# Keys first in the routing stage, head weights prepared earlier, feed-forward tails joined

### Which function is being tuned?

```python
# softmax cross-attention, keys and values
kv = (x_context @ Wkv).reshape(B, Nc, 2, H, D)          # H = D = 16
k = layernorm(k, ln_g, ln_b)                             # over each head's 16 features
# feed-forward of a local layer; HID = 682
h = h @ w1 + b1                                          # 256 -> 2 * 682
a, g = jnp.split(h, 2, axis=-1)
h = a * gelu(g, approximate=False)
x = x + h @ w2 + b2
```

### Which lines change?

Three things change. The preparation of the softmax attention's weights (centring Wk and Wq by head, and scaling) moves from the routing stage's VectorE stream into the linear attention, ahead of its last body, and its five loads go ahead of the later context loads. In the routing stage the keys come first: four banks take projected keys, one bank takes projected values, the sums and logarithms have two buffers each, and the streams of ScalarE and VectorE work one block ahead. In the local layers the columns of w1 are reordered on the host, so that the 42 value columns and the 42 gate columns of the last chunk lie in one run of 106 (the gate's at row 64, zeros between), and one product makes both.

```diff
-        KVS = NT // 2
+        KVS, KS = NT // 2, 4
...
-                sp.wait_ge(k_ready.sem, k_ready.at(KVS - 1, 1))
+                sp.wait_ge(v_ready.sem, v_ready.at(KVS - 1, 1))
                 load_weights(0, [2])
...
# TensorE, routing stage
                 def project_values(n):
+                    pe.wait_ge(v_copied.sem, v_copied.at(n - 1, 1))
...
+                            mm = nc.tensor.matmul(ps_y[2][:, t * D:(t + 1) * D], ctx[c][...], wkv[:, c, D:2 * D], ...)
...
                 def project_keys(n):
                     if n % 2 == 0:
                         pe.wait_ge(ctx_in[n // 2], 16 * C)
-                    pe.wait_ge(k_scaled.sem, k_scaled.at(n - 2, 1))
+                    if n >= KS:
+                        pe.wait_ge(k_scaled.sem, k_scaled.at(n - KS, 1))
...
+                            mm = nc.tensor.matmul(ps_h[n % KS][:, t * D:(t + 1) * D], ctx[c][...], wkv[:, c, 0:D], ...)
...
-                for n in range(KVS):
-                    project_values(n)
-                pe.wait_ge(centred, 1)
-                project_keys(0)
-                project_keys(1)
+                for n in range(KS):
+                    project_keys(n)
+                project_values(0)
+                project_values(1)
                 for n in range(KVS):
                     turn_keys(n)
+                    if n + KS < KVS:
+                        project_keys(n + KS)
                     if n + 2 < KVS:
-                        project_keys(n + 2)
+                        project_values(n + 2)
...
+                pe.wait_ge(v_copied.sem, v_copied.at(KVS - 1, 1))
...
# ScalarE, routing stage
-                for n in range(KVS):
-                    copy_values(n)
-                square_keys(0)
-                deviate_keys(0)
-                square_keys(1)
-                deviate_keys(1)
-                for n in range(KVS):
-                    copy_odd_keys(n)
-                    if n + 2 < KVS:
-                        square_keys(n + 2)
-                        deviate_keys(n + 2)
+                square_keys(0)
+                square_keys(1)
+                copy_values(0)
+                deviate_keys(0)
+                for n in range(KVS):
+                    if n + 2 < KVS:
+                        square_keys(n + 2)
+                    if n + 1 < KVS:
+                        deviate_keys(n + 1)
+                        copy_values(n + 1)
+                    if n > 0:
+                        copy_odd_keys(n - 1)
+                copy_odd_keys(KVS - 1)
...
# VectorE, routing stage
-                dve.wait_ge(head["in"], 80)
-                centre_heads(wkv[:, :, 0:D]).then_inc(centred, 1)
                 dve.wait_ge(cleared, 1)
                 sum_keys(0)
-                scale_keys(0)
-                sum_keys(1)
-                scale_keys(1)
                 for n in range(KVS):
-                    copy_even_keys(n)
-                    if n + 2 < KVS:
-                        sum_keys(n + 2)
-                        scale_keys(n + 2)
-
-                then(centre_heads(wq[:]))
...
+                    if n + 1 < KVS:
+                        sum_keys(n + 1)
+                    scale_keys(n)
+                    if n > 0:
+                        copy_even_keys(n - 1)
+                copy_even_keys(KVS - 1)
...
# VectorE, linear attention
+                def prepare_heads():
+
+                    dve.wait_ge(head["in"], 80)
+                    for w in (head["wkv"][:, :, 0:D], head["wq"][:]):
+                        heads = w.rearrange("p c (h d) -> p c h d", d=D1)
+                        then(nc.vector.tensor_reduce(sums[:], heads, AX.X, ALU.add))
+                        then(nc.vector.tensor_scalar(sums[:], sums[:], 1.0 / D1, None, ALU.mult))
+                        then(nc.vector.tensor_tensor(heads, heads, spread(sums[:], D1, 3), ALU.subtract))
...
                 with dve.Fori(0, PAIRS - 1) as i:
                     body(i, last=False)
+                prepare_heads()
                 body(PAIRS - 1, last=True)
...
# TensorE, local layers
                 def hidden(unit, j):
...
-                    for n, start in ((0, HID + j * P), (1, j * P)):
+                    if j < HC - 1:
+                        parts = [(0, FULL + j * P, P), (1, j * P, P)]
+                    else:
+                        parts = [(0, 2 * FULL, GATE_ROW + HL)]
+                    for n, start, m in parts:
                         for c in range(C):
                             mm = nc.tensor.matmul(to[0:m, n * S:(n + 1) * S], w1[:, c, start:start + m], centred[:, c, :], ...)
...
# host
+    def tails_joined(w):
+
+        gap = np.zeros((*w.shape[:-1], GATE_ROW - HL), w.dtype)
+        return np.concatenate([w[..., :FULL], w[..., HID:HID + FULL], w[..., FULL:HID], gap, w[..., HID + FULL:]], axis=-1)
```

More of the change, by code:

```diff
@@ L31 @@
 HL = HID - (HC - 1) * P
+FULL = HID - HL
+GATE_ROW = 64
 EPS = 1e-5
@@ L113, in attend_linear @@
         zeros = sb("zeros", [P, D])
+        sums = sb("sums", [P, C, H1])
         ps_kv = [pb(f"ps_kv{i}") for i in range(2)]
@@ L145, in attend_linear @@
         logit_done = sig("logit_done", 1)
+        prepared = st.enter_context(nc.semaphore("a_prepared"))
         weights = [(wq, io["L0_Wq"]), (wo, io["L0_Wo"]), (wg, io["Wg"])]
@@ L168, in _ @@
                 sp.dma_start(sh["small"][:], io["small"]).then_inc(loaded, 16)
-                with sp.Fori(1, PAIRS) as i:
-                    sp.wait_ge(kv_ready.sem, kv_ready.before(i, TT))
-                    sp.dma_start(ctx[:], io["ctxT"][:, :, bass.ds(i * W, W)]).then_inc(ctx_in, 16)
                 head = sh["head_weights"]
@@ L178, in _ @@
                 sp.dma_start(head["bias"][:], spread(io["L1_bp"], P, 0)).then_inc(head["in"], 16)
+                with sp.Fori(1, PAIRS) as i:
+                    sp.wait_ge(kv_ready.sem, kv_ready.before(i, TT))
+                    sp.dma_start(ctx[:], io["ctxT"][:, :, bass.ds(i * W, W)]).then_inc(ctx_in, 16)
                 sp.wait_ge(zeroed, 1)
@@ L399, in body, with then @@
                                             spread(bg[:], TT, 1), ALU.add).then_inc(logit_done.sem, 1)
+                head = sh["head_weights"]
+                made = [0]
+                def then(op):
+                    made[0] += 1
+                    op.then_inc(prepared, 1)
+                    dve.wait_ge(prepared, made[0])
+                def prepare_heads():
[5 more added lines that the diff above has]
+                        then(nc.vector.tensor_tensor(heads, heads, spread(sums[:], D1, 3), ALU.subtract))
+                    nc.vector.tensor_scalar(head["cols"][:, 2:4], head["cols"][:, 0:2], float(D1) ** 0.5, None, ALU.mult)
+                    nc.vector.tensor_scalar(head["bias"][:], head["bias"][:], sh["tanh"][:, 2:3], None, ALU.mult)
+                    nc.vector.tensor_scalar(head["wp"][:], head["wp"][:], sh["tanh"][:, 2:3], None, ALU.mult)
                 centre(0, 0)
@@ L462, in route_and_experts @@
         head = sh["head_weights"]
-        wkv, wq, wp, cols = (head[n] for n in ("wkv", "wq", "wp", "cols"))
+        wkv, cols = head["wkv"], head["cols"]
         k_all, v_all = sh["keys"], sh["values"]
@@ L467, in route_and_experts @@
         sq = [hid[0][:].rearrange("p c n -> p (c n)")[:, n * W:(n + 1) * W] for n in range(2)]
-        sums = sb("sums", [P, C, H1])
-        ss, lg = sb("ss", [P, 2 * H1]), sb("lg", [P, 2 * H1])
+        ss, lg = [sb(f"ss{n}", [P, 2 * H1]) for n in range(2)], [sb(f"lg{n}", [P, 2 * H1]) for n in range(2)]
         rn = [sb(f"rn{n}", [P, 2 * H1]) for n in range(2)]
-        KVS = NT // 2
+        KVS, KS = NT // 2, 4
         chain, counted, picked, routed = sem("chain"), sem("counted"), sem("picked"), sem("routed")
-        slots_found, cleared, centred, prepared = sem("slots_found"), sem("cleared"), sem("centred"), sem("prepared")
+        slots_found, cleared = sem("slots_found"), sem("cleared")
         ctx_in = [sem(f"ctx_in{n}") for n in range(PAIRS)]
@@ L556, in project_values @@
                 def project_values(n):
-                    if n % 2 == 0:
-                        pe.wait_ge(ctx_in[n // 2], 16 * C)
-                    pe.wait_ge(v_copied.sem, v_copied.at(n - 2, 1))
+                    pe.wait_ge(v_copied.sem, v_copied.at(n - 1, 1))
                     for t in range(2):
                         for c in range(C):
-                            mm = nc.tensor.matmul(ps_h[n % 2][:, t * D:(t + 1) * D], ctx[c][:, (2 * n + t) * P:(2 * n + t + 1) * P],
+                            mm = nc.tensor.matmul(ps_y[2][:, t * D:(t + 1) * D], ctx[c][:, (2 * n + t) * P:(2 * n + t + 1) * P],
                                                   wkv[:, c, D:2 * D], start=(c == 0), stop=(c == C - 1))
@@ L567, in project_keys @@
                 def project_keys(n):
-                    pe.wait_ge(k_scaled.sem, k_scaled.at(n - 2, 1))
+                    if n % 2 == 0:
+                        pe.wait_ge(ctx_in[n // 2], 16 * C)
```

(54 more changed lines are left out.)

### What does the profiler show before the change?

One profiled execution on the slowest core, in us unless ns is written; L12 is line 12 of the kernel. 1 busy time (PEld: TensorE's weight loads), 2 busy tenths in 40 slices (PEclk: granted clock), 3 DMA queues, 4 the chain that ended last, 5 costly groups with the idle time before them and its releaser, 6 DMA issues.

```text
span 1424.8 us, 22818 instructions
## 1 busy us (share of the span) xinstructions
PE 1281.1 (90%) x7682; PEld 895.2 (63%) x7682; DVE 648.2 (45%) x1518; ACT 671.5 (47%) x1741; POOL 360.5 (25%) x394
## 2 busy tenths in 40 slices
PE   7996989999468888885889999999999999999987
PEld 3554778898346566653356676666766676666665
DVE  1222520101058777773464545555455545555432
ACT  3332434343146666653355555555554555454532
POOL 2000400000312231101544334433344323442310
PEclk9997999999679999997899999999999999999999
DMA  3041659999400000000000000001001000000000
GB/s 128 15 133 29 226 179 317 329 312 328 151 8 9 9 12 6 1 2 17 1 1 1 1 1 1 0 2 45 1 16 40 21 1 8 9 8 9 0 9 22
DMA packets 57807, 85.79 MB, mean 60 GB/s; under 512 B 7484, under 2 KB 45712, under 8 KB 57712
## 3 DMA queue, kind: packets, MB, share of 16 engines
q1 hardware_dynamic: 55072, 77.36, 16.3%
q0 software_dynamic: 2640, 7.21, 1.4%
HBM read 74.33 MB, written 10.22 MB: 59 GB/s over the span
## 4 chain that ended last, share of the span: by engine, by line
PE 38%; issue 10%; POOL 3%; ACT 1%; DVE 1%; POOLq 0%; ACTq 0%; DVEq 0%; PEldq 0%
PE l_bank L1532 9%; PE l_bank L1477 8%; PE l_bank L1542 6%; PE l_bank L1498 3%; PE l_ps_o L1458 3%; PE l_ps_s L1431 3%; PE l_ps_t L1445 2%; PE l_ps_t L1490 2%; POOL l_R L1812 1%; POOL l_prob L1803 1%; PE l_bank L1522 1%; PE l_bank L1516 1%; ACT l_prob L1663 0%; POOL l_R L1825 0%; ACT l_probT L1670 0%
## 5 line engine op out<-in xcount | busy, mean ns | idle before, releaser
L1803 POOL TENSOR_TENSOR l_prob<-l_prob,l_rsum 128x768 f32<-128x768 f32 x64 | 94.0, 1469 | 424.2 <-DVE l_rsum L1889 424.2
L1477 PE MATMUL l_bank<-wqkv,l_hT 128*128 128x512 f32 x384 | 190.3, 622 | 3.8 <-ACT l_hT L1650 3.8
L1532 PE MATMUL l_bank<-l_centred,w 128*128 128x256 f32 (+1 forms) x768 | 176.9, 382 | 1.4 <-ACT l_centred L1716 1.4
L1532 PEld LDWEIGHTS l_bank<-l_centred,w 128*128 128x128 f32 (+1 forms) x768 | 131.8, 178 | 33.4 <-issue 9.8
L1663 ACT ACTIVATE l_prob<-l_prob,l_peak 128x128 f32<-128x128 f32 (+1 forms) x256 | 114.1, 448 | 73.0 <-DVE l_peak L1882 72.9
L1882 DVE CUSTOM_DVE_ANT_0 l_prob<-l_ps_s,l_mask 128x128 f32<-128x128 f32 (+1 forms) x256 | 75.9, 351 | 97.3 <-PE l_ps_s L1431 97.3
L1477 PEld LDWEIGHTS l_bank<-wqkv,l_hT 128*128 128x128 f32 x384 | 68.7, 195 | 71.3 <-issue 70.6
L1936 DVE SCALAR_TENSOR_TENSOR l_hid<-l_bank,cols,l_gelu 128x256 f32<-128x256 f32 x96 | 46.3, 482 | 119.1 <-ACT l_gelu L1724 119.1
L1072 ACT ACTIVATE h_prob<-h_ps_s,h_peak 128x256 f32<-128x256 f32 x256 | 98.6, 494 | 2.6 <-DVE h_peak L1155 2.6
L952 PE MATMUL h_ps_t<-const,h_prob 128*128 128x128 f32 x512 | 76.1, 282 | 23.0 <-DVE h_probT L1162 20.0
L1542 PE MATMUL l_bank<-l_hid,w 128*128 128x256 f32 (+1 forms) x384 | 96.2, 396 | 0.6 <-DVE l_hid L1936 0.6
(11 more groups left out here) (202 smaller groups left out, 2150.8 us busy)
## 6 DMA issues: line engine op xcount, KB each, us to landing
m_w<-W SPq DMA_DIRECT2D x46, 1024.0 KB, 7.7
wqkv<-F_wqkv SPq DMA_DIRECT2D x2, 1536.0 KB, 6.3
sorted_x<-a_zeros SPq DMA_DIRECT2D x1, 2944.0 KB, 13.2
m_b<-b SPq DMA_DIRECT2D x23, 128.0 KB, 8.5
m_xr<-sorted_x SPq DMA_DIRECT2D x23, 128.0 KB, 5.9
sorted_y<-m_y POOLq DMA_DIRECT2D x23, 128.0 KB, 6.2
w<-F_w SPq DMA_DIRECT2D x2, 1364.0 KB, 8.7
a_ctx<-ctxT SPq DMA_DIRECT2D x4, 512.0 KB, 4.7
```

The lines of the kernel that those rows point to most:

```text
L1477: mm = nc.tensor.matmul(ps("qkv"[n] + str(t), unit)[:], hT[:, c, t * P:(t + 1) * P], wqkv[:, c, n * INNER:(n + 1) * INNER], start=(c == 0) ...
L1532: mm = nc.tensor.matmul(to[0:m, n * S:(n + 1) * S], w1[:, c, start:start + m], centred[:, c, :], start=(c == 0), stop=(c == C - 1))
L1803: nc.gpsimd.tensor_tensor(blocks, blocks, spread(rsum[g % 2][:, :, 1:4], P, 3), ALU.mult).then_inc(prob_done.sem, 1)
```

### What were the times without the change?

| what | value |
|---|---|
| median of 3 runs | 1425.69 us (1422.74 to 1430.23) |
| profiled execution: its time, its span | 1426.8 us, 1424.8 us |
| PE busy | 1281.1 us (90%) |
| ACT busy | 671.5 us (47%) |
| DVE busy | 648.2 us (45%) |
| POOL busy | 360.5 us (25%) |
| mean granted TensorE clock | 0.963 of full speed |
| instructions | 22818 |

### Faster or slower?

Run time went down by 1.0%.

| | before | after |
|---|---|---|
| median of 4 runs each | 1426.20 us (1422.74 to 1430.23) | 1411.63 us (1409.77 to 1413.01) |
| ratio, 95% interval | | 0.9896 (0.9866 to 0.9926) |
| profiled execution: its time, its span | 1426.8 us, 1424.8 us | 1412.79 us, 1411.0 us |
| PE busy | 1281.1 us | 1265.0 us |
| instructions | 22818 | 22687 |

The kernel became 14.6 us faster. The first view after the change is TensorE's timeline in one local-layer unit, the chunks that the earlier trace rows showed: 28 passes in 6.21 us where there were 32 in 7.20 us, and the scores of the next step follow at once.

What follows compares the result with a forecast made beforehand. The prediction took TensorE to bound the local layers and weights to bound the expert stage. From 1425.7 us it took 14.4 for the joined tails and added 3.9 for the later experts: 1415 us, between 1406 and 1421.

Steps and rivals of the forecast that it cites:

- the tails: Local layers: two 42-row tail products become one of 106 rows, four of eight passes saved in 16 units, 14.4 us.
- the ring: Routing stage: odd-key copy, transposes, two projections and value copies wait on each other in a loop, some 5.9 us a turn.
- the slack that the forecast took for granted: Local layers: units that read the tail have slack of more than a microsecond, so the saved passes are all on the path.
- its strongest reason for a slower result: The ring costs its 4 us and the shorter tail only makes TensorE wait for gelu and gate; about 1430 us.
- The experts start 3.9 us later: Hand-over from routing to experts: near 189.8 us instead of 185.88, and the weight-bound expert stage carries that shift on.
- Moving the weights' preparation: Preparation of the head weights moves into idle VectorE time, worth a few tenths of a microsecond.
- The fast side, 1404 us: Strongest rival on the fast side, routing stage: the ring does not close, experts start some 7 us earlier than before.

### Why was the prediction right on the tails and too high on the ring?

The main cause of the measured 14.6 us is the joined tail. With the tails joined alone, and the routing stage as before, the kernel took 1411.76 us, ratio 0.9898 (0.9870 to 0.9925); the whole change took 1411.63 us, ratio 0.9896. With everything but the tails it took 1424.90 us, ratio 0.9989 (0.9975 to 1.0003).

- *Joining the tails takes four of eight matmul passes out of each of 16 units, 14.4 us, all on the path.* This held. The tail group's busy time fell from 30.8 to 16.4 us, and from the first hidden chunk to the last the layers took 644.4 us (753.9 to 1398.3) and not 659.3 (752.8 to 1412.1). TensorE stayed busy for 41.00 of 41.00 us of a stretch of the local layers, so neither the gelu nor the gate behind the shorter tail held it up: the slack that the forecast took for granted was there, and its strongest reason for a slower result is out. A pass took 383 ns from first to last with 42 rows of output and 379 with 106, so the rows joined were free. The Trainium skill, page "TensorE: Matmul & The Clock Gate", section "Step-by-step: what each phase is for", says that a matmul's throughput goes by the columns that stream in; the trace agrees in that the rows did not matter. By that section's one column in a cycle, 256 columns at 2.4 GHz would be an estimated 0.107 us; these float32 passes took 0.225 us each (32 in 7.20 us), and the measurement decides.
- *The reordered keys close a ring of ScalarE and TensorE, 5.9 us a turn.* In a ring each step waits for the one before it and the first for the last: here the copy of odd keys, the transposes, the projections of keys and values, the value copies, and the next copy of odd keys. The mechanism held: odd-key copies came 5.53 us apart, then 3.80 where no keys are left to project (4.0 had been forecast) and about 1.5 at the end (1.5), and ScalarE waited 16.0 us for projected values. The forecast read its transposes from a row of weight loads (half of 0.86 us; four transposes took 0.66) and put hand-offs on top of the rows' durations, although these overlap: two projections of 1.89 us started 1.73 us apart. When only the copy of odd keys was put ahead of the copy of values in ScalarE's loop, the copies came 4.33 us apart, and the kernel took 1402.68 us.
- *The experts start 3.9 us later, and their stage carries the shift on.* This is the term that was mis-sized. The start came 2.0 us later by the clock of the trace (187.89 against 185.88 us), 2.25 us counted from the start of the stage over two executions of each order, and most of that was gone by the first finished row tile (63.05 and 64.13 us from the start of the stage with the old order, 64.48 and 63.70 with the new: 0.5 us in the mean). The sum took the experts' first tile to be equally long in both orders. It was not: 1.13 us came back by the clock and 0.62 us by a wait that the next point tells. In the old order TensorE was busy for 2.09 of 5 us ahead of the experts and they began at 0.50 of the full clock, the 1.2 GHz level; with the new order it was busy for 3.59 of 5 us and they began at 0.74, a stretch partly at that level and partly at 2.4 GHz. The Trainium skill, page "TensorE: Matmul & The Clock Gate", section "What's actually happening", says that the gate follows how busy the engine has lately been; these two stretches agree. That no other difference between the two orders moved the clock was not tried. That the expert stage passes on what it is given did hold: from the first row tile to the first scores of the softmax attention it took 199.6 to 200.0 us in the profiled executions of all five kernels. The forecast's reason, that the stage is bound by its weights, did not: between 201 and 370 us of the kernel before TensorE was busy for 160.24 of 169 us, and its waits there were for ScalarE and VectorE.
- *Moving the weights' preparation is worth a few tenths of a microsecond.* The size was about right, but the sum left it out, and it came at a place that was not named. In the old order the last six of its VectorE instructions ran from 184.95 to 187.69 us, and VectorE's copy of the first transposed rows for the experts, which TensorE needs, stood behind them; TensorE idled 0.82 and 1.12 us for that copy, and 0.35 us in both executions with the preparation moved. No run moved the preparation alone.
- *The fast side, 1404 us, with no ring and the experts 7 us earlier.* The kernel with the two copies exchanged came to 1402.68 us, but counted from the start of the routing stage its experts began only 2.9 and 3.7 us earlier than with the old order (44.69 us against 47.62 and 48.42). That the two times lie so close is in part chance.

The forecast of 1415 us was thus 3.4 us above the 1411.63 measured because the routing stage was charged 3.9 us, and its true balance was about zero. It still came close because the tails carry the sum.

### What carries over to other kernels?

Where TensorE is busy without a gap, count its passes: two products over the same moving columns whose outputs together fit one tile are one pass (here 383 ns with 42 rows, 379 with 106). When streams of several engines work in program order one block ahead, walk round the loop once and add up every step that waits for the one before; a copy that stands behind a wait for later data can make a ring, and exchanging two steps opens it (here 5.53 to 4.33 us a block). A shift at a hand-over is measured at the next stage's first result and not at its first instruction: here 2.25 us at the first instruction were 0.5 us at the first result, because the order that started the experts earlier left TensorE idle ahead of them, at a lower clock, and left VectorE busy with work that the experts did not need.

### What did the runs show of the hardware that I had not expected?

The same 90 TensorE instructions, from the experts' first transposes to the first finished row tile, kept the engine busy for 14.6 us in both executions in which the key stage had ended idle and the experts began at 0.50 of the clock, for 13.6 and 13.4 us where they began at 0.82 and 0.74, and for 12.2 us with the ring opened, where the stretch from 176 to 191 us shows 1.00 throughout. That clock gave back about half of the 2.25 us by which the ring had made the experts late. And the linear attention, the same code in the changed kernel and in the one with the two copies exchanged, ended 3.6 us apart in two profiled executions, with a group of eight passes at 5.40 us in one and 3.70 us in the other, at a granted clock of 0.83 and 1.00 in the 10 us around it.
